# Two-layer attention and expert kernel: rings of five Q stacks and three later K stacks, and the program's steps laid out anew

### Which function is being tuned?

```python
    x = L0_attn_x
    xn = _layernorm(x, axis=-1)
    x = x + _L0_attn_ref(xn, ...) + _L0_ffn_ref(xn, ...)
    xn = _layernorm(x, axis=-1)
    x = x + _L1_attn_ref(xn, ...) + _L1_ffn_ref(xn, ...)

# attention
        scores = jnp.einsum('bhqd,bhkd->bhqk', q, k) / jnp.sqrt(HD)
        probs = jax.nn.softmax(where(causal, scores, -inf), axis=-1)
        out = jnp.einsum('bhqk,bhkd->bhqd', probs, v)   # then @ Wo.T (+ bo in layer 1)
# experts of layer 0
        topk_val, topk_idx = jax.lax.top_k(xf @ W_gate + b_gate, 2)
        h = jax.nn.relu(jnp.einsum('nd,edh->neh', xf, W1) + b1)
        y = jnp.einsum('neh,ehd->ned', h, W2) + b2      # weighted by topk_val, summed
# experts of layer 1
        gates = softmax(x_flat @ Wg + bg); the two largest, made to sum to 1
        expert_out = jnp.einsum('nd,edo->neo', x_flat, We) + be
```

### What was edited?

Rings: five buffers hold Q stacks in turn over all sets (before, four, one for each group of heads), three hold the K stacks of the second half (before, two). Steps: each Q and K stack has a load step of its own; the projections go in pairs through steps -26 to 0 (before, every second step from -27 to -13); maxima start two steps earlier, the expert tiles and the scatter two later, the gather four later, the sums of the gathered rows five later. Order inside a step: scores and the expert's first product now follow the transposes, projections, values and outputs, which move from the second to the third piece of maxima; the transpose of the split maxima moves from behind the second piece to the end of the step, on TensorE and VectorE; the outputs of a set move from the step's end to the third piece. The split of the maxima takes two instructions instead of four. In the lead-in, ScalarE sends the DMAs that pack the experts' weights between steps -40 and -33 (layer 0) and 4 and 11 (layer 1), where it sent all of them ahead of its first step; one GpSimd buffer of zeros clears the slots, the constants are set in another order, and GpSimd sets the ones of the K stacks.

```diff
-MAX0 = -10
+MAX0 = -12
+QRING, KRING = 5, 3
-STATS = {0: (-43, -42), 1: (-39, -38)}
-DEVIATIONS = {0: -41, 1: -37}
-NORMALISE = {0: (-40, -39), 1: (-36, -35)}
-XT = {(0, 0): -38, (0, 1): -37, (1, 0): -34, (1, 1): -33}
-VALUES = (-36, -35, -34, -33, -32, -31, -30, -29)
-GATES = -28
+STATS = {0: (-43, -42), 1: (-37, -36)}
+DEVIATIONS = {0: -41, 1: -35}
+NORMALISE = {0: (-40, -39), 1: (-34, -33)}
+XT = {(0, 0): -38, (0, 1): -37, (1, 0): -32, (1, 1): -31}
+VALUES = (-36, -35, -34, -33, -30, -29, -28, -27)
+GATES = -26
-SCATTER = tuple(-20 + a // 2 for a in range(NPICK))
-PROJ = {(0, 0): -27, (0, 1): -25, (0, 2): -23, (0, 3): -21, (1, 0): -19, (1, 1): -17, (1, 2): -15, (1, 3): -13}
-LOAD_Q = (-19, -15, -8, 0, 4, 8, 12, 16)
-LOAD_K = (-19, -15, -8, 0, -8, 0, 24, 32)
-TILE0 = -9
-GATHER = tuple(38 + a // 2 for a in range(NPICK))
-COMBINE = tuple(a + 2 for a in GATHER)
+SCATTER = tuple(-18 + a // 2 for a in range(NPICK))
+PROJ = {(0, 0): -26, (0, 1): -24, (0, 2): -18, (0, 3): -16, (1, 0): -10, (1, 1): -8, (1, 2): -2, (1, 3): 0}
+LOAD_Q = (-19, -15, -11, -7, 1, 5, 13, 19)
+LOAD_K = (-17, -13, -9, -3, -1, 9, 16, 25)
+TILE0 = -7
+GATHER = tuple(42 + a // 2 for a in range(NPICK))
+COMBINE = tuple(a + 3 for a in GATHER)
-Y = (20, 22, 51, 52)
-STORE = (48, 53)
+Y = (23, 31, 53, 54)
+STORE = (49, 55)
+PACK0, ATTENTION1, ORDER, PACK1 = -40, 1, (-35, 10), 4
...
         @block.scalar
         def _(act):
-            act.wait_ge(consts, 1)
...
-            load_experts(0)
...
-            load_experts(1)
...
+            act.wait_ge(consts, 1)
+            act.activation(scratch[:], half[:, 0:1], ACT.Exp)
             for g in PROGRAM:
                 step(g)
+                if 0 <= g - PACK0 < E:
+                    pack_expert(0, g - PACK0)
+                if g == ATTENTION1:
+                    load_attention()
+                if 0 <= g - PACK1 < E:
+                    pack_expert(1, g - PACK1)
...
             def split_maxima(q, n):
                 dve.wait_ge(mx_read, mx_done("max", q, n, len(pieces_of(n)) - 1))
                 m = GH * HT
-                link(dve.tensor_scalar(mrest[:], rmax[:, n % 2], -1.0, None, ALU.mult))
-                link(dve.tensor_copy(mparts[:, 0:m], mrest[:]))
-                link(dve.tensor_tensor(mrest[:], mrest[:], mparts[:, 0:m], ALU.subtract))
-                dve.tensor_copy(mparts[:, m:2 * m], mrest[:]).then_inc(msplit_ready, 1)
+                link(dve.tensor_scalar(mparts[:, 0:m], rmax[:, n % 2], -1.0, None, ALU.mult))
+                dve.scalar_tensor_tensor(out=mparts[:, m:2 * m], in0=rmax[:, n % 2], scalar=-1.0, in1=mparts[:, 0:m],
+                                         op0=ALU.mult, op1=ALU.subtract).then_inc(msplit_ready, 1)
...
@@ TensorE's step
                 for j in range(GH):
                     for piece in work[j:j + 1]:
                         maxima(*piece)
-                    if unit(g):
-                        scores(*unit(g), j)
-                    if j == 0 and tile_hidden(g):
-                        hidden(*tile_hidden(g))
-                    if j == 1:
-                        for n, q in at_step(g, TURN):
-                            turn_maxima(q, n)
+                    if j == 2:
                         for (c, k), q in at_step(g, XT):
                             turn_x(q, c, k)
...
-                    if j == 2 and tile_out(g):
+                    if j == 3 and tile_out(g):
                         expert_out(*tile_out(g))
+                    if unit(g):
+                        scores(*unit(g), j)
+                    if j == 0 and tile_hidden(g):
+                        hidden(*tile_hidden(g))
+                    if j == 2:
+                        for q, n in set_ended(g):
+                            turn_set(q, n)
+                for n, q in at_step(g, TURN):
+                    turn_maxima(q, n)
                 if unit(g - 1):
                     attend(*unit(g - 1))
-                for q, n in set_ended(g):
-                    turn_set(q, n)
```

More of the change, by code:

```diff
@@ L181, in uses @@
                 mx["max", q, n, k] = len(mx)
-            if unit(g):
-                st["unit", *unit(g), j] = len(st)
-            if j == 0 and tile_hidden(g):
-                st["hidden", *tile_hidden(g)] = len(st)
-            if j == 1:
-                for n, q in turns:
-                    mx["turn", q, n] = len(mx)
+            if j == 2:
                 for (c, k), q in at_step(g, XT):
@@ L196, in uses @@
                     mx["y", q, b] = len(mx)
-            if j == 2 and tile_out(g):
+            if j == 3 and tile_out(g):
                 st["out", *tile_out(g)] = len(st)
-        for q, n in set_ended(g):
-            mx["set", q, n] = len(mx)
+            if unit(g):
+                st["unit", *unit(g), j] = len(st)
+            if j == 0 and tile_hidden(g):
+                st["hidden", *tile_hidden(g)] = len(st)
+            if j == 2:
+                for q, n in set_ended(g):
+                    mx["set", q, n] = len(mx)
+        for n, q in turns:
+            mx["turn", q, n] = len(mx)
         for c, q in at_step(g, OT):
@@ L239, in attention_moe_kernel @@
         k_first = sb("k_first", [P, NG, GH, BANK], BF16)
-        k_second = sb("k_second", [P, 2, GH, BANK], BF16)
-        qs = sb("qs", [P, NG, GH, BANK], BF16)
+        k_second = sb("k_second", [P, KRING, GH, BANK], BF16)
+        qs = sb("qs", [P, QRING, GH, BANK], BF16)
         v = sb("v", [P, 2, NT, VROW])
@@ L246, in attention_moe_kernel @@
         attn = sb("attn", [P, KD, BANK])
-        wqk_raw = [m[:].rearrange("p a b -> p (a b)").rearrange("p (m k n) -> p m k n", m=2, k=KD) for m in (attn, otok)]
-        gateT = sb("gateT", [P, 2, T])
+        wqk_raw = [m[:].rearrange("p a b -> p (a b)").rearrange("p (m k n) -> p m k n", m=2, k=KD) for m in (otok, attn)]
+        gateT = sb("gateT", [GR, 2, T])
         mask = sb("mask", [P, BANK], BF16)
@@ L259, in attention_moe_kernel @@
         rmax0 = sb("rmax0", [P, GH * HT])
-        mrest = sb("mrest", [P, GH * HT])
+        scratch = sb("scratch", [P, 1])
         mparts = sb("mparts", [P, MROWS * GH * HT], BF16)
@@ L321, in attention_moe_kernel @@
         qk_stored = [sem(f"qk_stored{n}") for n in range(KD)]
-        q_loaded = [sem(f"q_loaded{n}") for n in range(NG)]
+        q_loaded = [sem(f"q_loaded{n}") for n in range(QRING)]
         k_first_loaded = [sem(f"k_first_loaded{n}") for n in range(NG)]
-        k_second_loaded = [sem(f"k_second_loaded{n}") for n in range(2)]
+        k_second_loaded = [sem(f"k_second_loaded{n}") for n in range(KRING)]
         logits_ready = sem("logits_ready")
@@ L380, in tile_no_of, with set_no, second_no @@
             return q * NTILE + t
+        def set_no(q, n):
+            return q * NSETS + n
+        def second_no(q, n):
+            return q * NG + n - NG
         @block.sync
@@ L425, in load_stack, with scores_done @@
                     row += rows
-            def scores_done(q, n):
+            def scores_done(q, u):
                 if q >= 0:
-                    sp.wait_ge(st_read, st_done("unit", q, LAST[n], GH - 1))
+                    sp.wait_ge(st_read, st_done("unit", q, u, GH - 1))
             def load_q(q, n):
-                scores_done(*((q, n - NG) if n >= NG else (q - 1, n + NG)))
-                load_stack(q, n, 1, qs[:, n % NG], q_loaded[n % NG])
+                before, last = divmod(set_no(q, n) - QRING, NSETS)
+                scores_done(before, LAST[last])
+                buf = set_no(q, n) % QRING
+                load_stack(q, n, 1, qs[:, buf], q_loaded[buf])
             def load_k(q, n):
                 if n < NG:
-                    scores_done(q - 1, n + NG)
+                    scores_done(q - 1, FIRST[n + NG] + HT - 1)
                     load_stack(q, n, 0, k_first[:, n], k_first_loaded[n])
                 else:
-                    scores_done(*((q, n - 2) if n >= NG + 2 else (q - 1, n + 2)))
-                    load_stack(q, n, 0, k_second[:, n % 2], k_second_loaded[n % 2])
+                    before, last = divmod(second_no(q, n) - KRING, NG)
+                    scores_done(before, LAST[last + NG])
+                    buf = second_no(q, n) % KRING
+                    load_stack(q, n, 0, k_second[:, buf], k_second_loaded[buf])
             def load_maxima(q, n):
@@ L445, in load_maxima @@
                 for a in range(MROWS):
-                    row = qs[STACK + a:STACK + a + 1, n % NG].rearrange("p h (n q) -> p (h n) q", q=P)
+                    row = qs[STACK + a:STACK + a + 1, set_no(q, n) % QRING].rearrange("p h (n q) -> p (h n) q", q=P)
                     sp.dma_start(row, mT[a * GH * HT:(a + 1) * GH * HT, :]).then_inc(mrow_loaded, 16)
@@ L480, in step @@
                     load_weights(*tile_turned(g, -1))
-                for n, q in at_step(g, TURN):
+                for n, q in at_step(g - 1, TURN):
                     load_maxima(q, n)
@@ L504, in _ @@
             for c in range(2):
```

(101 more changed lines are left out.)

9 lines of the change are left out of this document (4 added, 5 removed).

### What did one profiled run look like?

One profiled execution on the slowest core, in us unless ns is written; L12 is line 12 of the kernel. 1 busy time (PEld: TensorE's weight loads), 2 busy tenths in 40 slices (PEclk: granted clock), 3 DMA queues, 4 the chain that ended last, 5 costly groups with the idle time before them and its releaser, 6 DMA issues.

```text
span 3473.6 us, 62128 instructions
## 1 busy us (share of the span) xinstructions
PE 3118.6 (90%) x19184; PEld 1628.7 (47%) x19184; DVE 2411.6 (69%) x7450; ACT 2015.5 (58%) x4953; POOL 1034.4 (30%) x1241
## 2 busy tenths in 40 slices
PE   3599998989899999998989999898999999989898
PEld 1354554435355454444446455453444545444343
DVE  3577677777776676767776776677776777677765
ACT  1366665555566666555666665655555666655555
POOL 2315133151422314233151421414223141331512
PEclk9899999999999999999999999999999999999999
DMA  7636444263654636345264553626446364452632
GB/s 207 180 118 193 125 156 133 82 190 97 179 156 130 185 109 185 106 120 170 78 198 137 175 154 101 191 81 170 130 120 184 118 191 134 148 140 78 190 99 76
DMA packets 310088, 496.18 MB, mean 143 GB/s; under 512 B 52992, under 2 KB 221184, under 8 KB 309248
## 3 DMA queue, kind: packets, MB, share of 16 engines
q1 hardware_dynamic: 276128, 417.56, 40.8%
q0 software_dynamic: 24576, 67.14, 6.3%
q10 hardware_dynamic: 9056, 7.49, 1.0%
HBM read 344.42 MB, written 152.84 MB: 143 GB/s over the span
## 4 chain that ended last, share of the span: by engine, by line
PE 68%; DVE 15%; issue 5%; DMA 4%; POOL 3%; ACT 2%; ACTq 2%; SPq 0%; DVEq 0%; POOLq 0%
PE po L1067 13%; PE pmx L1017 11%; PE pst L1002 10%; PE pst L1051 9%; PE pmx L1135 6%; DVE rmax L778 4%; PE pst L1036 4%; PE pst L1146 3%; DMA yk<-y_slots,slot 3%; PE pmx L1104 3%; DVE pmx L782 3%; PE pst L1025 3%; PE pmx L1101 2%; PE pst L1073 2%; PE pmx L1085 2%
## 5 line engine op out<-in xcount | busy, mean ns | idle before, releaser
L638 ACT ACTIVATE probs<-pst 128x512 f32<-128x512 f32 (+3 forms) x3072 | 1413.8, 495 | 785.0 <-PE pst L1002 773.9
L550 POOL TENSOR_SCALAR_AFFINE_SELECT probs<-probs 128x512 f32<-128x512 f32 x512 | 331.9, 648 | 1935.1 <-ACT probs L638 1934.5
L1017 PE MATMUL pmx<-k_first,qs 96*128 96x512 bf16 (+2 forms) x2048 | 692.4, 349 | 132.2 <-DVE rmax L782 59.4
L778 DVE TENSOR_REDUCE rmax<-pmx 128x1 f32<-128x512 f32 x1024 | 661.1, 683 | 128.2 <-PE pmx L1017 122.8
L1002 PE MATMUL pst<-qs,k_first 98*128 98x512 bf16 (+3 forms) x2048 | 696.5, 346 | 12.2 <-DMA qs<-mT 11.8
L1067 PE MATMUL po<-probs,v 128*32 128x512 f32 (+3 forms) x6144 | 673.3, 511 | 10.4 <-POOL probs L550 5.4
L782 DVE CUSTOM_DVE_ANT_0 pmx<-pmx,mask,rmax 128x128 f32<-128x128 f32 (+3 forms) x1024 | 538.9, 555 | 164.3 <-PE pmx L1017 138.8
L782 DVE CUSTOM_DVE_ANT_0 pmx<-pmx,mask 128x128 f32<-128x128 f32 (+3 forms) x1024 | 484.5, 511 | 154.1 <-PE pmx L1017 151.5
L1017 PEld LDWEIGHTS pmx<-k_first,qs 96*128 96x128 bf16 x2048 | 201.2, 99 | 429.8 <-DVE rmax L782 131.1
L1017 PE MATMUL pmx<-k_second,qs 96*128 96x128 bf16 (+3 forms) x1024 | 306.0, 302 | 17.0 <-DVE rmax L782 5.6
L1002 PE MATMUL pst<-qs,k_second 98*128 98x512 bf16 (+3 forms) x1024 | 299.0, 301 | 0.0
(11 more groups left out here) (113 smaller groups left out, 3613.7 us busy)
## 6 DMA issues: line engine op xcount, KB each, us to landing
wt<-w_tiles SPq DMA_DIRECT2D x184, 513.0 KB
qk_parts<-parts SPq DMA_DIRECT2D x256, 192.0 KB
xg<-x_slots SPq DMA_DIRECT2D x368, 128.0 KB
y_slots<-ys SPq DMA_DIRECT2D x368, 128.0 KB
wt<-w_tiles SPq DMA_DIRECT2D x184, 256.0 KB
qs<-qk_parts SPq DMA_DIRECT2D x128, 192.0 KB, 4.1
qs<-qk_parts SPq DMA_DIRECT2D x128, 128.0 KB, 4.0
k_first<-qk_parts SPq DMA_DIRECT2D x64, 192.0 KB, 3.9
```

Of the source, the lines that this page charges most:

```text
L550: pool.affine_select(out=tri, in_=tri, compare_op=ALU.is_ge, fill=0.0, base=0, pattern=[[0, GH], [1, P]], channel_multiplier=-1).then_inc( ...
L638: act.activation(probs[:, u % 2, j, 0:w], ps[:, 0:w], ACT.Exp, scale=DH ** -0.5).then_inc(st_read, 1)
L778: dve.tensor_reduce(rmax0[:, col:col + 1], src, AX_X, ALU.max).then_inc(mx_read, 1)
L1017: pe.matmul(bk[:, 0:b - a], qs[0:STACK, n % NG, j, t % HT * P:(t % HT + 1) * P], keys[0:STACK, j, 0:b - a], start=True, stop=True).then_in ...
```

### How fast was the old version?

| | before |
|---|---|
| time, median of 3 runs | 3478.28 us (3474.13 to 3484.28) |
| the profiled execution's own time | 3475.36 us |
| its span in the profile | 3473.6 us |
| TensorE (PE) busy | 3118.6 us, 90% |
| VectorE (DVE) busy | 2411.6 us, 69% |
| ScalarE (ACT) busy | 2015.5 us, 58% |
| GpSimd (POOL) busy | 1034.4 us, 30% |
| chain that ended last | PE 68%, DVE 15%, issue 5%, DMA 4%, POOL 3%, ACT 2% |

### Did it help?

New time over old: 0.9596, so faster.

| | before | after |
|---|---|---|
| time, median of 4 runs each, taken together | 3480.34 us (3474.13 to 3484.28) | 3338.02 us (3336.86 to 3341.76) |
| ratio | | 0.9596, 95% interval 0.9581 to 0.9611 |
| span of the profiled execution | 3473.6 us | 3336.3 us |
| busy PE / DVE / ACT / POOL | 3118.6 / 2411.6 / 2015.5 / 1034.4 us | 3119.1 / 2358.7 / 1983.1 / 1031.3 us |

To see where the 137.3 us of span lie, I cut both spans at the first and at the last of the exponentials: these belong to the same steps of the program in both kernels (step 0 of the first round, step 47 of the last). The lines are from the timeline of their source line, of the kernel before and of the one after; "first and last start" is the pair that is read.

A forecast was written before the change was run, and what follows sets the result against it. The prediction took TensorE as the bound, busy 3118.6 of 3473.6 us with its matmuls unchanged. Terms of 70 (steady part), 30 and 15 us (lead-in) and 0 (end) summed to 115 us, giving 3363 us, range 3310 to 3420.

The forecast's parts named there:

- The term of the steady part: Steady part: nearly all of TensorE's 69.8 us wait at the transpose of the split maxima goes; booked at 70 us.
- the lead-in: Before the first exponential: 30 us from ScalarE's DMAs sent between steps, 15 us from filling TensorE's idle time; 45 us.
- the end: Last 64 us: the gather lies four steps later, but last units wait behind gathers already; booked at 0.
- with the other waits unchanged: Steady part: the 70 us count only the split's wait; TensorE's other waits are taken as staying the same.
- counterweight to VectorE's load: Steady part: more even places of projections and outputs work against returning waits for banks; no size of its own.
- The claim that evener places of the projections relieve VectorE: Steady part: more even places of projections work against waits for banks from a busy VectorE; no separate size.
- the other term, forecast at 15 us: Lead-in, 80 to 120 us: maxima ahead of the first tile and half the projections put off fill TensorE's idle time; 15 us.
- The feared slower case: Each of 128 projections holds TensorE up by two VectorE passes of 0.69 us: 177 us, about 3540 us; slower chance 0.06.
- its idle 355 us: Whole kernel: TensorE is busy 3118.6 of 3473.6 us, so its 355 us of idle time can be won.

### Why was the prediction right, and which term was too small?

The forecast was 3363 us in a range of 3310 to 3420 us; the kernel took 3338.02 us, 0.9596 of the time before (0.9581 to 0.9611). The direction was right, and so in the main was the mechanism (TensorE waits less for VectorE). The term of the steady part was too small by 44 us; the lead-in and the end, forecast too well by 13 and 9 us, hid part of that.

**The main cause is the new order of the work inside a step, in two shares of like size.** With the whole order put back (the transpose of the split maxima, scores, projections, outputs at their old places in the step) and everything else left new, the kernel took 3452.65 us, 115 us more than the changed kernel, and the stretch between the first and the last exponential (the steady part) was 3318.4 us, against 3314.8 us before the change and 3200.4 us after it. That is the whole gain of the steady part (114.4 us). It stands on top of the new table of steps and the new rings: the new order on the old table was not run.

**The steady term, forecast at 70 us, measured 114.4 us.** The prediction took off the wait of TensorE for the split of the maxima, 69.8 us from 360 to 3280 us, and left its other waits unchanged. With the transpose of the split maxima alone put back into the middle of the step the kernel took 3402.28 us, 64 us more. So this move was worth about what was booked for it, but that the figures lie so close is partly luck: with the shorter split TensorE waited only 31.5 us for it there (360 to 3150 us), and the other half of the 64 us came otherwise. The step that failed is "with the other waits unchanged". With the rest of the order alone put back (scores ahead of the transposes and projections, these behind the second piece of maxima, set outputs at the step's end) the kernel took 3404.54 us, 66.5 us more: the row maxima's wait for VectorE's reductions was 75.9 us from 360 to 3150 us there, against 38.0 us in the changed kernel (all its waits together: some 33 us more, half of the 66.5). Which of the moved pieces does most of this was not tried. The prediction saw that projections and outputs were moved, and used it only as a counterweight to VectorE's load; it gave the move no term. The two parts are not quite additive: 64 + 66.5 us alone, 115 us together.

**Part of this gain came through TensorE's clock, for which the prediction had no term.** The mean granted clock of an execution was 0.971 to 0.977 in the runs of the kernel before, 0.981 to 0.982 in those of the changed kernel, and 0.967 to 0.971 with the whole order put back. By the clock records of the traces TensorE ran at the lower of its two levels (1.2 GHz) for 146 us of the steady part before and 51 us after; with the transpose put back it was 102 us, with the rest of the order 137 us, with both 154 us. An estimate from these: if all work in that time takes at most twice as long, the clock is worth at most 48 of the 114.4 us, 26 of the 64, 43 of the 66.5. It can be much less between before and after, where TensorE's busy time in the steady part fell by only 11 us (3056.0 to 3045.1) and its idle time by 103.5 us (258.8 to 155.3). Waits and clock changed together in these runs, and their shares were not measured apart.

**The claim that evener places of the projections relieve VectorE was wrong in its reason.** With the projections alone put back on every second step from -27 to -13 the kernel took 3365.74 us, 27.7 us more, while TensorE's waits for VectorE at the projections stayed as they were (33.5 us against 32.1) and at the row maxima grew by 6.3 us (44.3 against 38.0). What grew most was the wait for the gathered tokens of the expert tiles, from 1.4 to 23.0 us between 360 and 3150 us: GpSimd runs the scatters and the low parts of the projections in one order, and a low part that waits for ScalarE holds the scatters behind it. That it is this order and not the stack loads that stand beside the projections was read from the trace, not tried, and it is not the whole reason: the kernel before, with the same projection steps, has no such wait from 360 to 3280 us.

**The rings gain nothing by themselves; they carry the new steps.** With rings and table new and the order old, the steady part is as long as before. That they gain nothing may be gains and losses that cancel; this was not taken apart. But with four Q buffers and the old Q load steps together, maxima still starting at step -12, TensorE waited for two stacks in every round, 222.3 us in 32 waits, and the kernel took 3584.99 us, more than before the change. Whether the new order would also run with four buffers and maxima from step -10 was not tried.

**The lead-in (up to the first exponential), forecast at 45 us, measured 32.1 us.** Most of it are the DMAs that ScalarE sent ahead of its work, forecast at 30 us: with them alone put back the first exponential started 27.3 us later (135.1 against 107.8 us), behind a wait of TensorE of 47.4 us for ScalarE's first output; part of that is won back later, so the whole kernel took 3358.53 us, 20.5 us more. That leaves some 5 us for the other term, forecast at 15 us (maxima ahead of the first tile, half of the projections put off), which was not tried by itself.

**The end (from the last exponential), forecast at 0, cost 9.2 us.** The prediction said that the last units wait behind gathers already, and gave the later gathers no price. They stand between the last masks on GpSimd, and from the last exponential to the transposes of the last set's output it is 6.1 us instead of 3.0 (3308.2 to 3314.3 us; before, 3454.7 to 3457.7). The larger part is the last output projections, 12.7 us instead of 6.9: behind the last exponentials the granted clock was 0.53 after and 0.68 before, and each group of four matmuls took 2.08 us, where before only the first was as slow (1.91 us) and the other three took 1.03 us. Why the clock stayed down in the one kernel and rose in the other was not tried.

**The feared slower case** (each projection holding TensorE up for two VectorE passes, 177 us) did not come: the projections waited 37.2 us in the whole span.

A word on reading TensorE's busy time: the prediction took its idle 355 us as what can be won. Between the two kernels this held: busy time stayed (3118.6 and 3119.1 us) and idle time fell from 355.0 to 217.2 us. But with the transpose put back the span grew by 65.4 us and 50.3 us of that showed as busy time (3169.4 us), though each profile records the same 19184 matmuls. The Trainium skill, page "Perfetto Trace Analysis", section "Identifying the Most-Contended Engine", says that the busy share of matmuls is not a good measure of how close a kernel is to its roofline, because pipelined instructions look smaller in the trace. This case agrees in that the same matmuls read 50 us apart. Part of these 50 us is the lower clock, by the estimate above at most 26 us; what the rest is was not shown. The start times of a marker instruction told the parts apart where busy time did not.

### What carries over to other kernels?

When several engines walk through one list of steps in a fixed order, ask of each instruction on the critical engine how long ago its input was asked for: moving one small transpose from the middle of a step to its end was worth 64 us, and moving the scores behind the transposes and projections, with the places that go with it, was worth as much again. Buffers and load steps are part of the same change: without the new order they gained nothing, and the new steps without the fifth buffer and its load steps lost 247 us. Price a reordering by all waits that it touches, not by the one that it names, look at the granted clock beside the waits, and cut spans at a marker that both kernels share.

### What did the runs show of the hardware?

A stand of TensorE cost more than itself. In the kernel with four Q buffers TensorE stood for 8 us (0.14 us busy from 998 to 1006 us); the granted clock went from 1.00 to 0.75 in that stretch and then to 0.50, the lower level of 1.2 GHz, for the 14 us that followed, though TensorE was busy for 13.90 of them, and was back at 1.00 from 1023.3 us on. A 512-column matmul took 0.63 us in this time and 0.38 us after it. The Trainium skill, page "TensorE: Matmul & The Clock Gate", section "Part 1: The HAM clock gate", has two levels of the clock, half after idling and full after sustained work; the rows agree with the two levels and with the fall after a stand, but work alone did not bring the full clock back soon: TensorE was busy for 13.90 us of 14 at the lower level. How much of the 247 us this cost was not measured apart.
